# One transfer for all rows of a batch's sums, inverses and shifts, in a kernel of two attentions behind a two-layer network

## The chip, the cores and the metric

The program runs on one core of one Trainium2 chip. The metric is the device time of one execution in microseconds (us), and three executions of the kernel before were timed. A profiled execution, recorded by the hardware profiler, gives every instruction's start and duration; all rows below come from that one. The engines are TensorE (PE, with PEld for its weight loads), VectorE (DVE), ScalarE (ACT), GpSimd (POOL) and SyncE (SP), which only waits and issues DMA transfers. Sixteen DMA engines move the data.

## What is computed

The input x is 16 x 256 x 128 (batch, position, feature). Four blocks follow one another, each as `x = layernorm(x + block(x))`:

```python
x = _layernorm(x + _L0_attn_ref(x, ...))   # linear recurrence over positions and an MLP
x = _layernorm(x + _L0_ffn_ref(x, ...))    # 8 experts, the 2 best of each token
x = _layernorm(x + _L1_attn_ref(x, ...))   # attention, 16 heads of 8, called L below
x = _layernorm(x + _L1_ffn_ref(x, ...))    # 4 experts that are attentions, the 2 best of each token, called E below
```

What concerns us are the two attentions. Both are softmax attentions over 256 positions:

```python
attn = softmax(einsum("bhqd,bhkd->bhqk", q, k) * scale)
out = einsum("bhqk,bhkd->bhqd", attn, v)
```

In E each expert attends only among its own tokens, and its result is weighted by the token's share.

## The kernel before, in words

The kernel is one program in which every engine has its own list of instructions, written out by hand, and semaphores tie them. `program_order` lays down one order of steps for all engines. First come the recurrence and the experts of the first layer, and then, from about 500 us, the attentions: periods `r`, one per batch, of 24 slots `i` each. In period r the scores and products of E for batch r are computed, and beside them parts of other batches: the maxima of E for batch r+1 from slot 14, L for batch r+2 in slots 0 to 7, the projection of E's output of batch r-2 in slots 2 and 6. Each engine runs its slots in order, so an instruction that waits holds up all behind it on that engine.

A tile of 128 partitions holds 4 groups (`J = 4`) of 32 rows (`ROW = 32`), one group per head. For L a group is split again in two halves of 16 rows (`PACK`). Three kinds of small transfers move single rows of such a tile; SP issues them all, in `attention_sync`:

- **Row sums.** The product of probabilities and values has a row of ones among the values, so one row in each group of `o_e` (two, one per choice of expert) and of `o_l` (two) holds the softmax sums. `rows_of_sums` moves them to `sums_e` (L1108, 8 transfers) and `sums_l` (L1112, 8 transfers), spread over all 128 partitions so that VectorE's reciprocal (L1590, L1615) is short.
- **Inverses.** The reciprocals go to DRAM, to `scratch_e` (L1124) and `scratch_l` (L1152), and from there back, each row to all partitions of its group: `on_e` (L1141, 4 transfers of 32 partitions x 8 KB, 1 MB in all) and `on_l` (L1157, 8 transfers of 16 partitions x 2 KB). GpSimd multiplies `o_e` by `on_e` (L1274, four products in slots 9 to 12) and `o_l` by `on_l` (L1307, slot 16). `scratch_e` has a line for each group, with both choices in it.
- **Shifts.** The negated maxima, transposed by TensorE and copied by ScalarE to `shiftT_e` and `shiftT_l`, go to one row of each group of the queries: `q_high` (L1130, 4 transfers, in slots 4 and 9) and `qT` (L1164, 4 transfers).

What is around them: GpSimd rounds the queries and keys of the next batch to half precision between its products (`round_q`, L1190, in slots 11, 14, 17 and 22; `round_k`, L1201, in slots 12, 15, 20 and 0 of the next period). TensorE's maxima of the next batch (`max_scores`, matmuls `ps<-k_high,q_high` in L1663) wait for the first of each. The transfer of `on_e` (slot 7 of SP) waits until TensorE has projected the batch before from the old `on_e` (`E.out_ps`, slot 6).

Of the kernel before, what the change touches and what calls it, by code (L numbers as in the profile page):

```python
# [7 lines left out]
F32 = mybir.dt.float32  # L8
# [6 lines left out]
B, S, D = 16, 256, 128  # L15
# [209 lines left out]
def program(nc, a, out):  # L225
    with ExitStack() as ctx:
# [777 lines left out]
        with ExitStack() as ph:  # L1004
# [40 lines left out]
            on_e = sb2("on_e", [P, CHOICES, G, S])  # L1045
            scratch_e = nc.dram_tensor("scratch_e", [J, CHOICES * G * S], F32).ap()
            scratch_l = nc.dram_tensor("scratch_l", [2 * J, 2 * S], F32).ap()
# [53 lines left out]
            def attention_sync(sp):  # L1101
                def rows_of_sums(b, kind):

                    for j in range(J):
                        if kind is E:
                            for c in range(CHOICES):
                                row, to = ROW * j + 3 * HD * c, ROW * j + 16 * c
                                sp.dma_start(sums_e[to:to + 16, :], o_e[row:row + 1, c, :, :]).then_inc(E.sums_landed, DMA)  # L1108
                        else:
                            for c in range(2):  # L1110
                                row = ROW * j + PACK * c
                                sp.dma_start(sums_l[row:row + PACK, :], o_l[row:row + 1, :, :]).then_inc(L.sums_landed, DMA)  # L1112

                def slot(r, i):
                    if i == 2 and through_memory(r - 1):
                        b = r - 1
                        sp.wait_ge(E.o_ready, G * (b + 1))
                        rows_of_sums(b, E)
                    if i == 5 and through_memory(r - 1):
                        b = r - 1  # L1120
                        sp.wait_ge(E.inverse_ready, b + 1)
                        if b > 0:
                            sp.wait_ge(E.inverse_landed, J * DMA * b)
                        sp.dma_start(scratch_e.rearrange("j (c x) -> (j c) x", x=64), inverse_e[:]).then_inc(E.inverse_stored, DMA)  # L1124
                    if i in (4, 9) and valid(r):
                        b, part = r, i // 9
                        sp.wait_ge(E.shiftT_ready, 2 * b + part + 1)
                        for j in range(J):
                            row = ROW * j + SHIFT_E
                            sp.dma_start(q_high[row:row + 1, b % 2, 2 * part:2 * part + 2], shiftT_e[2 * j:2 * j + 2, :])\  # L1130
                              .then_inc(E.shift_landed, DMA)
                    if i == 10 and valid(r + 2):
                        sp.wait_ge(L.o_ready, 2 * (r + 3))
                        rows_of_sums(r + 2, L)
# [12 lines left out]
                    if i == 13 and valid(r + 2):  # L1147
                        b = r + 2
                        sp.wait_ge(L.inverse_ready, b + 1)
                        if b > 0:  # L1150
                            sp.wait_ge(L.inverse_landed, 2 * J * DMA * b)
                        sp.dma_start(scratch_l.rearrange("j (c x) -> (j c) x", x=32), inverse_l[:]).then_inc(L.inverse_stored, DMA)  # L1152
                        if b > 0:
                            sp.wait_ge(L.out_ps, b)
                        sp.wait_ge(L.inverse_stored, DMA * (b + 1))
                        for j in range(2 * J):
                            sp.dma_start(on_l[PACK * j:PACK * (j + 1)].rearrange("p c s -> p (c s)"),  # L1157
                                         scratch_l[j].partition_broadcast(PACK)).then_inc(L.inverse_landed, DMA)
                    if i == 17 and valid(r + 3):
                        b = r + 3  # L1160
                        sp.wait_ge(L.shiftT_ready, b + 1)
                        for j in range(J):
                            row = ROW * j + SHIFT_L
                            sp.dma_start(qT[row:row + 1, b % 2], shiftT_l[G * j:G * (j + 1), :]).then_inc(L.shift_landed, DMA)  # L1164

                return slot

            def attention_gpsimd(pool):
# [52 lines left out]
                def slot(r, i):  # L1221
# [48 lines left out]
                    if i in (9, 10, 11, 12) and through_memory(b):  # L1270
                        g = i - 9
                        if g == 0:
                            pool.wait_ge(E.inverse_landed, J * DMA * (b + 1))
                        pool.tensor_tensor(on_e[:, :, g], o_e[:, :, g], on_e[:, :, g], ALU.mult).then_inc(E.on_ready, 1)  # L1274
# [30 lines left out]
                    if i == 16 and valid(b):  # L1305
                        pool.wait_ge(L.inverse_landed, 2 * J * DMA * (b + 1))
                        pool.tensor_tensor(on_l[:], o_l[:], on_l[:], ALU.mult).then_inc(L.on_ready, 1)  # L1307
# [7 lines left out]
            def attention_scalar(act):  # L1315
# [41 lines left out]
                def slot(r, i):  # L1357
# [64 lines left out]
                    if i in (4, 9) and valid(b):  # L1422
                        part = i // 9
                        act.wait_ge(E.shiftT_ps, 2 * b + part + 1)
                        if 2 * b + part > 0:
                            act.wait_ge(E.shift_landed, J * DMA * (2 * b + part))
                        act.copy(shiftT_e[:], x0[0:H // 2, :]).then_inc(E.shiftT_ready, 1)
                    b = r + 3
                    if i == 17 and valid(b):
                        act.wait_ge(L.shiftT_ps, b + 1)  # L1430
                        if b > 0:
                            act.wait_ge(L.shift_landed, J * DMA * b)
                        act.copy(shiftT_l[:], x0[0:H, 0:S]).then_inc(L.shiftT_ready, 1)
# [21 lines left out]
            def attention_vector(v):  # L1455
# [128 lines left out]
                def follow_ups(r, i):  # L1584
                    b = r - 1
                    if i == 4 and through_memory(b):
                        v.wait_ge(E.sums_landed, 2 * J * DMA * (b + 1))
                        if b > 0:
# [22 lines left out]
                    if i == 12 and valid(b):  # L1611
                        v.wait_ge(L.sums_landed, 2 * J * DMA * (b + 1))
                        if b > 0:
# [46 lines left out]
            def attention_tensor(pe, take):  # L1660
# [13 lines left out]
                def scores(r, i, c, n):  # L1674
# [5 lines left out]
                    if c == 0 and n == 0:  # L1680
                        if p == 0:
                            pe.wait_ge(kind.shift_landed, J * DMA * (2 * b + 1 if kind is E else b + 1))
                        if kind is E and p % PAIRS == 0:
                            pe.wait_ge(s.q_low_ready, G * b + blk + 1)
                            pe.wait_ge(s.k_low_ready, G * b + blk + 1)
                        if p == 8:
                            pe.wait_ge(E.shift_landed, J * DMA * (2 * b + 2))
                        take(i % 2, kind.probs_ready, kind.pairs * b + p + 1)
# [407 lines left out]
```

## Time and profile before

| what | value |
|---|---|
| timed runs (3), median | 1460.83 us (1459.84 to 1465.52) |
| the profiled execution, its own time | 1461.02 us |
| its span, first to last instruction | 1459.2 us |
| busy: TensorE, its weight loads | 1207.2 us (83%), 727.6 us (50%) |
| busy: VectorE, ScalarE, GpSimd | 964.8 us (66%), 731.8 us (50%), 663.0 us (45%) |
| DMA, queue of SP and ACT | 65240 packets, 77.18 MB, 18.3% of 16 engines |
| mean granted clock of TensorE | 0.890 |

The span is what the rows divide; the 1.8 us between span and time lie around it. Busy shares are means over a program of different stages, so they don't say what one transfer is worth. For that a period of the attentions is read by itself: in which order SP issues, when a transfer lands, and which engine waited for it.

### The profile page before, as it was taken

To read this page: it belongs to the slowest core of one execution; us is meant where nothing else is said; L and a number is where in the kernel's file an instruction comes from. 1 tells how busy PE (TensorE), PEld (TensorE's weight loads), DVE (VectorE), ACT (ScalarE), POOL (GpSimd) and SP (SyncE) were. 2 spreads that over 40 slices of the span, in tenths; PEclk is the share of its full clock that TensorE was granted. 3 is DMA by queue.
4 is the path that set the end of the run, shared out by engine and by line. 5 is a ranking of instruction groups with operands and counts; after the bars stand their busy time and mean duration, and the time that the engine had idled before them with its cause. 6 is when DMAs were issued, how large, how long until landed. Compare 5 with 4: busy or idle time off the path is not lost.

```text
span 1459.2 us, 30569 instructions
## 1 busy us (share of the span) xinstructions
PE 1207.2 (83%) x11664; PEld 727.6 (50%) x11664; DVE 964.8 (66%) x2280; ACT 731.8 (50%) x1244; POOL 663.0 (45%) x1054
## 2 busy tenths in 40 slices
PE   5877785667658789999998988899899988998885
PEld 2554574555224344555545554555455555555443
DVE  4789432345368887777776778777777767757534
ACT  3654332224332566565665656566565655653531
POOL 3367333743467254464543636346364433443430
PEclk7999799788575899999998999999999999998978
DMA  9800465642110001001020110201101011110110
GB/s 342 341 23 33 136 190 164 179 145 87 27 27 23 6 6 41 24 22 37 9 45 3 43 32 14 44 4 42 33 14 41 5 44 24 22 43 5 34 36 8
DMA packets 69480, 87.52 MB, mean 60 GB/s; under 512 B 22062, under 2 KB 54104, under 8 KB 65880
## 3 DMA queue, kind: packets, MB, share of 16 engines
q1 hardware_dynamic: 65240, 77.18, 18.3%
q0 software_dynamic: 4096, 8.40, 2.0%
q8 instruction: 94, 1.54, 0.5%
q14 instruction: 50, 0.41, 0.1%
HBM read 52.16 MB, written 32.21 MB: 58 GB/s over the span
## 4 chain that ended last, share of the span: by engine, by line
PE 43%; DVE 27%; ACT 7%; POOL 7%; issue 6%; SPq 6%; DMA 3%; DVEq 0%; ACTq 0%; POOLq 0%
PE ps L1663 19%; DVE mneg_e L1478 8%; PE ps L1741 7%; PE ps L840 4%; PE ps L1764 3%; PE ps L936 3%; DVE mneg_l L1478 3%; POOL gathered L544 2%; SPq L1112 2%; PE ps L949 2%; SPq L1108 2%; DVE q L1533 1%; PE ps L1879 1%; PE ps L1761 1%; DVE equal L1504 1%
## 5 line engine op out<-in xcount | busy, mean ns | idle before, releaser
L1321 ACT ACTIVATE probs<-ps 128x1024 f32<-128x1024 f32 x384 | 389.9, 1024 | 251.2 <-PE ps L1663 249.8
L1478 DVE TENSOR_REDUCE mneg_e<-ps 128x2 f32<-128x512 f32 x512 | 337.3, 685 | 62.3 <-PE ps L1663 59.7
L1663 PE MATMUL ps<-k_high,q_high 32*128 32x256 f16 x1024 | 163.9, 285 | 50.2 <-DVE mneg_e L1478 42.9
L1478 DVE TENSOR_REDUCE mneg_l<-ps 128x2 f32<-128x512 f32 x256 | 167.5, 682 | 46.1 <-PE ps L1663 43.3
L1741 PE MATMUL ps<-probs,v_e 128*32 128x256 f32 x2048 | 140.9, 394 | 8.1 <-ACT v_e L1346 4.7
L1663 PE MATMUL ps<-q_high,k_high 32*128 32x256 f16 x1024 | 141.8, 277 | 4.0 <-ACT probs L1321 3.3
L1663 PE MATMUL ps<-q_low,k_high 32*128 32x256 f16 x1024 | 141.0, 274 | 0.0
L1663 PE MATMUL ps<-q_high,k_low 32*128 32x256 f16 x1024 | 140.2, 273 | 0.0
L1663 PEld LDWEIGHTS ps<-k_high,q_high 32*128 32x128 f16 x1024 | 54.3, 93 | 96.1 <-DVE mneg_e L1478 63.5
L1274 POOL TENSOR_TENSOR on_e<-o_e,on_e 128x512 f32<-128x512 f32 x60 | 75.6, 1272 | 58.1 <-DMA on_e<-scratch_e 58.1
L1663 PE MATMUL ps<-kT,qT 32*128 32x256 f16 x512 | 74.5, 282 | 33.1 <-DVE mneg_e L1478 16.1
L1201 POOL CAST k_high<-k 128x512 f16<-128x512 f32 x64 | 39.4, 615 | 132.7 <-ACT k L1337 132.7
L1533 DVE SCALAR_TENSOR_TENSOR q<-ps,bq,pick 128x256 f32<-128x256 f32 x128 | 55.7, 477 | 56.8 <-PE ps L1663 36.1
L527 POOL DMA_INDIRECT by_expert<-x_all,places x64 | 64.2, 1002 | 57.2 <-DVE places L781 40.9
L1663 PEld LDWEIGHTS ps<-q_high,k_high 32*128 32x128 f16 x1024 | 48.6, 93 | 77.4 <-issue 49.6
L1741 PEld LDWEIGHTS ps<-probs,v_e 128*32 128x32 f32 x2048 | 54.2, 111 | 61.8 <-issue 22.3
L1268 POOL CAST routeT<-routeT 21x256 f16<-21x256 f32 x16 | 6.2, 387 | 172.9 <-ACT routeT L1409 172.9
L1663 PE MATMUL ps<-wo,on_e 128*128 128x128 f32 x480 | 84.5, 348 | 0.0
L1663 PEld LDWEIGHTS ps<-wo,on_e 128*128 128x128 f32 x480 | 77.7, 254 | 4.0 <-issue 0.8
L544 POOL DMA_INDIRECT gathered<-by_expert,places x64 | 62.6, 979 | 36.9 <-DMA by_expert<-y_tokens 18.4
L1663 PE MATMUL ps<-x5T,wq 128*128 128x256 f32 x256 | 74.3, 414 | 4.6 <-ACT k L1337 3.9
L1764 PE MATMUL ps<-x5T,wk 128*128 128x256 f32 x256 | 75.2, 422 | 0.0
(245 smaller groups left out, 2524.7 us busy)
## 6 DMA issues: line engine op xcount, KB each, us to landing
by_expert<-expert_w SPq DMA_DIRECT2D x12, 1536.0 KB, 14.4
expert_w<-in_expert_w SPq DMA_DIRECT2D x48, 321.0 KB, 3.7
on_e<-scratch_e SPq DMA_DIRECT2D x60, 256.0 KB, 4.8
tokens<-by_expert SPq DMA_DIRECT2D x48, 128.0 KB, 2.8
by_expert<-y_tokens SPq DMA_DIRECT2D x48, 128.0 KB, 1.9
on_l<-scratch_l SPq DMA_DIRECT2D x128, 32.0 KB, 1.8
sums_l<-o_l SPq DMA_DIRECT2D x128, 2.0 KB
q_high<-shiftT_e SPq DMA_DIRECT2D x128, 2.0 KB
```

Source lines behind the costliest of these rows:

```text
L527: pool.indirect_dma_start(by_expert[g], bass.IndirectOffsetOnAxis(ap=places[:, n, at:at + 1], axis=0), x_all[:, at, :], None).then_inc(z.s ...
L544: pool.indirect_dma_start(gathered[:, k % 2, n, t, :], None, by_expert[g], bass.IndirectOffsetOnAxis(ap=places[:, n, k * CT + t:k * CT + t ...
L840: return pe.matmul(o, l, r, start=start, stop=stop)
L936: last = pe.matmul(out_bank[:, at:at + D], h_moe[:, q % 2, k, at:at + P], expert_w[:, q % 3, j, (HB + k) * P:(HB + k + 1) * P], start=k == ...
L1201: pool.tensor_copy(k_high[:, b % 2, g], k32[:, g % 2]).then_inc(s.k16_ready, 1)
L1274: pool.tensor_tensor(on_e[:, :, g], o_e[:, :, g], on_e[:, :, g], ALU.mult).then_inc(E.on_ready, 1)
L1321: act.activation(probs[:, probs_slot(r, i)].rearrange("p j s -> p (j s)"), s_banks(i).rearrange("p j s -> p (j s)"), ACT.Exp, scale=0.5 if ...
L1478: v.tensor_reduce(to, tiles(max_bank(k)), axis=AX, op=ALU.max, negate=True).then_inc(kind.max_used, 1)
L1533: last = v.scalar_tensor_tensor(q32[:, g % 2, c, :], x0[:, c * S:(c + 1) * S], bq[:, c, g:g + 1], pick[:, c, :], ALU.add, ALU.mult)
L1663: return pe.matmul(o, l, r, start=start, stop=stop)
L1741: last = pe.matmul(x1[ROW * j:ROW * (j + 1), to * S:(to + 1) * S], values, probs[:, probs_slot(r, first + 2 * t + j // 2), j % 2, c * S:(c ...
L1764: last = pe.matmul(x0[:, c * S:(c + 1) * S], wk[:, c, g, :], x5T[:, b % 2], start=False, stop=True, skip_group_check=True)
```

## The change

One transfer takes the place of one per row. The sums of E go in two transfers (one per choice) instead of eight, those of L in one instead of eight; the shifts of E and of L in one instead of four; `on_l` is written by one transfer instead of eight, and `on_e` by two (one per choice) instead of four (one per group). For the latter the table in DRAM is turned round: `scratch_e` has the choice outermost and then the group. The counts that the semaphores are compared with follow. The diff, cut to its core:

```diff
-            scratch_e = nc.dram_tensor("scratch_e", [J, CHOICES * G * S], F32).ap()
+            scratch_e = nc.dram_tensor("scratch_e", [CHOICES, J, G * S], F32).ap()
...
-                    for j in range(J):
-                        if kind is E:
-                            for c in range(CHOICES):
-                                row, to = ROW * j + 3 * HD * c, ROW * j + 16 * c
-                                sp.dma_start(sums_e[to:to + 16, :], o_e[row:row + 1, c, :, :]).then_inc(E.sums_landed, DMA)
-                        else:
-                            for c in range(2):
-                                row = ROW * j + PACK * c
-                                sp.dma_start(sums_l[row:row + PACK, :], o_l[row:row + 1, :, :]).then_inc(L.sums_landed, DMA)
+                    if kind is E:
+                        for c in range(CHOICES):
+                            sp.dma_start(sums_e[c * P // 2:(c + 1) * P // 2, :],
+                                         o_e[3 * HD * c:P:ROW, c].rearrange("j g s -> j (g s)")).then_inc(E.sums_landed, DMA)
+                    else:
+                        sp.dma_start(sums_l[:], o_l[0:P:PACK].rearrange("j c s -> j (c s)")).then_inc(L.sums_landed, DMA)
...
-                        sp.dma_start(scratch_e.rearrange("j (c x) -> (j c) x", x=64), inverse_e[:]).then_inc(E.inverse_stored, DMA)
+                        sp.dma_start(scratch_e.rearrange("c j (p x) -> (c j p) x", x=64), inverse_e[:]).then_inc(E.inverse_stored, DMA)
...
-                        for j in range(J):
-                            row = ROW * j + SHIFT_E
-                            sp.dma_start(q_high[row:row + 1, b % 2, 2 * part:2 * part + 2], shiftT_e[2 * j:2 * j + 2, :])\
-                              .then_inc(E.shift_landed, DMA)
+                        sp.dma_start(q_high[SHIFT_E:P:ROW, b % 2, 2 * part:2 * part + 2].rearrange("j g c s -> j (g c s)"), shiftT_e[:])\
+                          .then_inc(E.shift_landed, DMA)
...
-                        for j in range(J):
-                            sp.dma_start(on_e[ROW * j:ROW * (j + 1)].rearrange("p c g s -> p (c g s)"),
-                                         scratch_e[j].partition_broadcast(ROW)).then_inc(E.inverse_landed, DMA)
+                        for c in range(CHOICES):
+                            sp.dma_start(on_e[:, c].rearrange("p g s -> p (g s)"),
+                                         scratch_e[c].unsqueeze(1).broadcast_to([J, ROW, G * S])).then_inc(E.inverse_landed, DMA)
...
-                        for j in range(2 * J):
-                            sp.dma_start(on_l[PACK * j:PACK * (j + 1)].rearrange("p c s -> p (c s)"),
-                                         scratch_l[j].partition_broadcast(PACK)).then_inc(L.inverse_landed, DMA)
+                        sp.dma_start(on_l[:].rearrange("p c s -> p (c s)"),
+                                     scratch_l.unsqueeze(1).broadcast_to([2 * J, PACK, 2 * S])).then_inc(L.inverse_landed, DMA)
...
-                        for j in range(J):
-                            row = ROW * j + SHIFT_L
-                            sp.dma_start(qT[row:row + 1, b % 2], shiftT_l[G * j:G * (j + 1), :]).then_inc(L.shift_landed, DMA)
+                        sp.dma_start(qT[SHIFT_L:P:ROW, b % 2].rearrange("j g s -> j (g s)"), shiftT_l[:]).then_inc(L.shift_landed, DMA)
```

## Rows read from the trace of the kernel before

**Rows 1.** The page, part 4: chain that ended last, by engine, by line.

```profile
PE 43%; DVE 27%; ACT 7%; POOL 7%; issue 6%; SPq 6%; DMA 3%; DVEq 0%; ACTq 0%; POOLq 0%
PE ps L1663 19%; DVE mneg_e L1478 8%; PE ps L1741 7%; PE ps L840 4%; PE ps L1764 3%; PE ps L936 3%; DVE mneg_l L1478 3%; POOL gathered L544 2%; SPq L1112 2%; PE ps L949 2%; SPq L1108 2%; DVE q L1533 1%; PE ps L1879 1%; PE ps L1761 1%; DVE equal L1504 1%
```

**Rows 2.** Timeline of SP, one period: start, duration in us, line, transfer, count.

```profile
987.55 1.70 SPq L1141 DMA_DIRECT2D on_e<-scratch_e  x4
992.63 2.38 SPq L1130 DMA_DIRECT2D q_high<-shiftT_e  x4
995.06 4.99 SPq L1112 DMA_DIRECT2D sums_l<-o_l  x8
...
1003.11 4.33 SPq L1157 DMA_DIRECT2D on_l<-scratch_l  x8
1011.31 2.59 SPq L1164 DMA_DIRECT2D qT<-shiftT_l  x4
1036.29 4.99 SPq L1108 DMA_DIRECT2D sums_e<-o_e  x8
```

**Rows 3.** Waits of SP's queue: us in total, times, longest us.

```profile
SPq L1141 <- PE ps L1663: 41.1, 13, 5.9
```

**Rows 4.** Waits of all engines, two rows: us in total, times, longest us.

```profile
POOL on_e L1274 <- DMA on_e<-scratch_e: 58.1, 15, 5.5
...
DVE inverse_l L1615 <- DMA sums_l<-o_l: 28.5, 14, 6.0
```

**Rows 5.** Chain that ended last, 355 to 440 us: start, us, what.

```profile
389.62 2.35 DMA sums_l<-o_l
...
396.98 1.78 DMA on_l<-scratch_l
```

**Rows 6.** DMA packets in windows: on_e (6.2 us), shift, sums_e, loads (1.4 us).

```profile
DMA packets 201, 1.07 MB, mean 172 GB/s; under 512 B 68, under 2 KB 72, under 8 KB 72
q1 hardware_dynamic: 200, 1.05, 74.4%
...
DMA packets 4, 0.00 MB, mean 3 GB/s; under 512 B 2, under 2 KB 4, under 8 KB 4
...
DMA packets 32, 0.00 MB, mean 12 GB/s; under 512 B 32, under 2 KB 32, under 8 KB 32
...
DMA packets 155, 0.57 MB, mean 407 GB/s; under 512 B 16, under 2 KB 16, under 8 KB 155
q1 hardware_dynamic: 155, 0.57, 99.3%
```

**Rows 7.** Timeline of GpSimd, four periods: start, us, instruction, idle before and releaser.

```profile
566.26 0.61 POOL L1201 CAST k_high<-k 128x512 f16<-128x512 f32 x1 [0.17 <-ACT k L1337]
...
994.53 2.49 POOL L1274 TENSOR_TENSOR on_e<-o_e,on_e 128x512 f32<-128x512 f32 x2 [3.61 <-DMA on_e<-scratch_e]
...
998.75 0.61 POOL L1201 CAST k_high<-k 128x512 f16<-128x512 f32 x1
...
1007.60 0.64 POOL L1201 CAST k_high<-k 128x512 f16<-128x512 f32 x1 [2.43 <-ACT k L1337]
...
1247.84 0.61 POOL L1201 CAST k_high<-k 128x512 f16<-128x512 f32 x1
...
1305.15 0.61 POOL L1201 CAST k_high<-k 128x512 f16<-128x512 f32 x1
```

**Rows 8.** Timeline of TensorE, the first maxima of the next batch, same periods.

```profile
571.15 0.27 PE L1663 MATMUL ps<-k_high,q_high 32*128 32x256 f16 x1 [0.58 <-DVE mneg_l L1478]
...
1002.28 0.26 PE L1663 MATMUL ps<-k_high,q_high 32*128 32x256 f16 x1
...
1252.04 0.26 PE L1663 MATMUL ps<-k_high,q_high 32*128 32x256 f16 x1 [1.88 <-DVE mneg_l L1478]
...
1305.86 0.26 PE L1663 MATMUL ps<-k_high,q_high 32*128 32x256 f16 x1 [0.30 <-issue]
```

**Rows 9.** Timeline of VectorE in the last period but one.

```profile
1307.57 0.68 DVE L1478 TENSOR_REDUCE mneg_e<-ps 128x2 f32<-128x512 f32 x1
```

More of the change, by code:

```diff
@@ L1117, in slot @@
                         sp.wait_ge(E.o_ready, G * (b + 1))
-                        rows_of_sums(b, E)
+                        rows_of_sums(E)
                     if i == 5 and through_memory(r - 1):
@@ L1122, in slot @@
                         if b > 0:
-                            sp.wait_ge(E.inverse_landed, J * DMA * b)
-                        sp.dma_start(scratch_e.rearrange("j (c x) -> (j c) x", x=64), inverse_e[:]).then_inc(E.inverse_stored, DMA)
+                            sp.wait_ge(E.inverse_landed, CHOICES * DMA * b)
+                        sp.dma_start(scratch_e.rearrange("c j (p x) -> (c j p) x", x=64), inverse_e[:]).then_inc(E.inverse_stored, DMA)
                     if i in (4, 9) and valid(r):
@@ L1150, in slot @@
                         if b > 0:
-                            sp.wait_ge(L.inverse_landed, 2 * J * DMA * b)
+                            sp.wait_ge(L.inverse_landed, DMA * b)
                         sp.dma_start(scratch_l.rearrange("j (c x) -> (j c) x", x=32), inverse_l[:]).then_inc(L.inverse_stored, DMA)
@@ L1272, in slot @@
                         if g == 0:
-                            pool.wait_ge(E.inverse_landed, J * DMA * (b + 1))
+                            pool.wait_ge(E.inverse_landed, CHOICES * DMA * (b + 1))
                         pool.tensor_tensor(on_e[:, :, g], o_e[:, :, g], on_e[:, :, g], ALU.mult).then_inc(E.on_ready, 1)
@@ L1305, in slot @@
                     if i == 16 and valid(b):
-                        pool.wait_ge(L.inverse_landed, 2 * J * DMA * (b + 1))
+                        pool.wait_ge(L.inverse_landed, DMA * (b + 1))
                         pool.tensor_tensor(on_l[:], o_l[:], on_l[:], ALU.mult).then_inc(L.on_ready, 1)
@@ L1425, in slot @@
                         if 2 * b + part > 0:
-                            act.wait_ge(E.shift_landed, J * DMA * (2 * b + part))
+                            act.wait_ge(E.shift_landed, DMA * (2 * b + part))
                         act.copy(shiftT_e[:], x0[0:H // 2, :]).then_inc(E.shiftT_ready, 1)
@@ L1431, in slot @@
                         if b > 0:
-                            act.wait_ge(L.shift_landed, J * DMA * b)
+                            act.wait_ge(L.shift_landed, DMA * b)
                         act.copy(shiftT_l[:], x0[0:H, 0:S]).then_inc(L.shiftT_ready, 1)
@@ L1586, in follow_ups @@
                     if i == 4 and through_memory(b):
-                        v.wait_ge(E.sums_landed, 2 * J * DMA * (b + 1))
+                        v.wait_ge(E.sums_landed, CHOICES * DMA * (b + 1))
                         if b > 0:
@@ L1611, in follow_ups @@
                     if i == 12 and valid(b):
-                        v.wait_ge(L.sums_landed, 2 * J * DMA * (b + 1))
+                        v.wait_ge(L.sums_landed, DMA * (b + 1))
                         if b > 0:
@@ L1681, in scores @@
                         if p == 0:
-                            pe.wait_ge(kind.shift_landed, J * DMA * (2 * b + 1 if kind is E else b + 1))
+                            pe.wait_ge(kind.shift_landed, DMA * (2 * b + 1 if kind is E else b + 1))
                         if kind is E and p % PAIRS == 0:
@@ L1686, in scores @@
                         if p == 8:
-                            pe.wait_ge(E.shift_landed, J * DMA * (2 * b + 2))
+                            pe.wait_ge(E.shift_landed, DMA * (2 * b + 2))
                         take(i % 2, kind.probs_ready, kind.pairs * b + p + 1)
```

4 lines of the change are left out of this document (2 added, 2 removed).

## The prediction, written before the changed kernel ran

> **What bounds the kernel now.** I read the chain that ended last first [rows 1]. TensorE holds 43% of it and VectorE 27%, most of that in scores (L1663) and in the maxima behind them; SP's issuing (SPq) has 6% and landings (DMA) 3%, 0.09 x 1459 = 131 us together, startup and experts included. Of the lines that the change touches, only two stand by name: L1112 (row sums of the first attention, L) and L1108 (those of the second, E), 2% each. From about 500 us on the program is a row of nearly equal periods of some 61 us, one per batch. SP's queue in one of them [rows 2] shows what is to be merged: eight sums transfers take 4.99 us to issue, four shifts 2.4 to 2.6 us, eight on_l 4.33 us, four on_e 1.70 us. The waits say who cares. SP itself waits 41.1 us in 13 periods at L1141 for TensorE to be done with the old on_e [rows 3], so the table of E goes out at TensorE's time, not at SP's. GpSimd then waits 58.1 us in 15 periods for that table, and VectorE 28.5 us in 14 for the sums of L [rows 4]. Two landings matter, then: sums_l, and on_e.
>
> **Issues that go away.** A sums transfer costs 4.99/8 = 0.62 us of issuing, an on_l one 0.54, a shift 0.6, an on_e one 0.42 [rows 2]. Each is about as dear with 2 rows (a shift) as with 16 (sums), so I take one merged transfer at one old price; were its price to grow with its rows, only a gain below would shrink. Sums of L: 8 to 1, 4.4 us earlier. Sums of E: 8 to 2, 3.7 us. on_l: 8 to 1, 3.8 us. Shifts: 4 to 1, 1.9 us, three times a period. on_e: 4 to 2, 0.8 us. What of this lies on the path?
> - *Sums of E and scratch_e*: the reciprocal comes to its turn in VectorE's order after the maxima; it is no row of the waits worth naming, and behind it on_e waits for TensorE anyway [rows 3]. I take 2 us over the run, bounds 0 and 6.
> - *Sums of L*: at most the 28.5 us of VectorE's wait [rows 4], 2 us a period. Only if they land earlier, which the next part decides.
> - *Before the first E batch* no on_e is in flight, and there the chain runs straight through the last sums_l and the last on_l of a set [rows 5]. Merged they save at most 4.4 + 3.8 us by the prices above, less some 2 us since one larger transfer moves more at once: 6 us, once (bounds 0 and 9).
> - The shifts land ahead of their use in the middle periods; nothing for them.
>
> **The transfer that changes its shape: on_e.** Before, four transfers of 32 rows of 8 KB, each row read from one line of DRAM; after, two whose target is 128 partitions of 4 KB and whose source is 4 lines, each repeated 32 times. On how many DMA engines does that run? Rows tell how transfers are dealt out now: each engine that takes part ends with a small packet. One shift transfer of 2 rows leaves 4 packets, 2 of them small: 2 engines. Two sums transfers of 16 rows leave 32, 16 each: 16 engines. The on_e window has 68 small packets, less 4 of two shifts beside it 64, or 16 for each of the four [rows 6]. So the outer count of the shape sets the engines, up to 16. The merged on_e has an outer count of 128 on one side and 4 on the other, a case the trace does not hold: bounds 4 and 16. I take 4, since the source's 4 lines with their repeats can't be walked as 16 equal shares in one outer step, and since the 2-row shift was held to its source's count too.
> The Trainium skill ("DMA: Bandwidth & Descriptors", section "Why a DMA increments its semaphore by 16 and not by 1") states that a transfer runs on the largest number of engines, at most 16, that divides the slowest dimension of both sides; by it 128 and 4 give 4, and the sum is the one below. The 2-row and 16-row counts agree; no run so far shows 4 against 128. Its section "Rules for kernel authors" also advises joining small transfers; by that alone the time would be that of rival B.
>
> **What 4 engines cost.** Now the 128 packets of 8 KB keep the engines at 74.4% of 6.2 us [rows 6], 4.6 us if all were full; with the ragged end I take 4.8 us. One busy engine moves, in the load phase with 4 KB packets, 407 GB/s / 16 / 0.993 = 25.6 GB/s [rows 6]. Four move 102.5 GB/s: 1.05 MB / 102.5 = 10.2 us. So on_e lands 10.2 - 4.8 = about 5.4 us later (issuing one transfer less saves nothing, as the engines are the limit). Bounds: 0 with 16 engines; and with the slower rate of the present on_e (1.05 MB / 4.6 us / 16 = 14 GB/s an engine) 18.5 us, 14 us later. I stay near the load's rate: the 14 GB/s come at 16 engines on one line, a sum of 228 GB/s, and four engines stay under half of that.
>
> **Who waits for it.** GpSimd's order at L1274 is: two products of on_e, q_high, a product, k_high, a product. The table is issued at 987.55 [rows 2], the first product starts at 994.53, k_high ends at 999.36 [rows 7], and TensorE uses q_high and k_high of the next batch from 1002.28 [rows 8]: a cover of 2.9 us. In 12 of the 14 periods that have such a successor the cover is 2.8 to 4.3 us; the first is 571.15 - 566.87 = 4.3, the last 1252.04 - 1248.45 = 3.6 [rows 7, 8], their sum 41.8 us. In the last two TensorE starts 0.1 us after k_high (1305.86 after 1305.76 in the first of them), but VectorE takes up its result only at 1307.57, so I count 1.6 us of cover each [rows 7 to 9]. With 5.4 us of delay TensorE, whose program is in order, stalls 12 x 5.4 - 41.8 = 23 us in the twelve and 2 x 3.8 = 7.6 us in the two: 31 us. After it GpSimd soon is in step again: 8 us behind k_high it waited 2.4 us for the next k anyway [rows 7]. The merged sums of L queue behind on_e on the same engines, so they land near the old time, and TensorE's new wait covers VectorE's there: nothing of the 28.5 us is counted.
>
> **The sum.** The profiled execution took 1461.0 us (span 1459.2 and 1.8 around it), the median of the three runs 1460.8, so no correction. 1461.0 - 6 (first L batch) - 2 (sums of E) + 31 = **1484 us**, 1.6% slower.
>
> **Rivals.**
> - *A, the forecast: four engines, late table.* Where the delay is 5 to 8 us, 1478 to 1520 us (each us more costs 14). Chance 0.60.
> - *B, on_e keeps 16 engines.* Then it lands as now, and the merged sums pay: 6 + 2 us as above, and of VectorE's 28.5 us about a third, 9 us, as L1112's 2% of 1459 us are some six sets of 4.99 us [rows 1, 2] in 16 periods: 1444 us; at most all 28.5, 1424. For it speaks the target's 128 rows, against it the 2-row shift, which spread no further than its source. Chance 0.18.
> - *C, four engines, but the cover holds.* The point is a delay under 3.5 us, the mean cover of the twelve; above that the change loses. If the present on_e is held by its one line and the new one not, or TensorE's next batch comes later anyway, stall and gains cancel: 1455 to 1468 us. Chance 0.15.
> - *D, four engines at 14 GB/s each.* 14 us later: 12 x 14 - 42 + 2 x 12.4 = 151 us, about 1604 us. Chance 0.07.
>
> **How the numbers follow.** A change under 0.5% (1453.7 to 1468.3) is about what a measurement of this kernel can't tell from none. Faster: B but for a little, and a little of C, 0.17. Same: most of C and edges of A and B, 0.17. Slower: A and D, 0.66. The range takes in B's likeliest value and A's slower end, 1442 to 1520, and leaves out D and the far end of B.
>
> **What would show it.** Right: the packets of on_e at a quarter of the DMA engines for about 10 us; GpSimd's wait for on_e near 9 us a period instead of 3.9; a new wait of TensorE for GpSimd's k_high (or q_high), some 2 us a period; SP's sums at one or two issues of 0.6 us; VectorE's wait for sums_l hardly less. Wrong: a DMA share near 1 in that window (B), no wait of TensorE for GpSimd (C). It would also be wrong if TensorE's stall makes its granted clock fall more often than now, which isn't in the sum.

## The result, and the profile after

The changed kernel takes 1523.84 us (median of 10 runs; 1511.35 to 1526.67) where the kernel before, run beside it, takes 1461.75 (10 runs; 1453.22 to 1467.30): a ratio of 1.0408, 95% interval 1.0374 to 1.0443. It is slower, as forecast, but by 62 us and not by 23, and the time lies 4 us above the range. The profiled execution took 1518.79 us; its span is 1516.9 us. Lines of the code behind the change are 8 lower than before (L1663 is L1655), those in SP's part 2 to 8 lower: the issue of on_e is L1136.

The chain that ended last, by engine and by line:

```profile
PE 39%; DVE 25%; DMA 13%; POOL 10%; issue 7%; ACT 5%; SPq 1%; DVEq 0%; ACTq 0%; POOLq 0%
PE ps L1655 17%; DMA on_e<-scratch_e 11%; DVE mneg_e L1470 9%; PE ps L1733 6%; PE ps L840 5%; PE ps L1756 3%; POOL on_e L1266 3%; PE ps L936 2%; POOL gathered L544 2%; PE ps L949 2%; DVE mneg_l L1470 1%; PE ps L1871 1%; POOL q_low L1187 1%; DVE equal L1496 1%; ACT h_moe L631 1%
```

Against [rows 1], SP's issuing fell from 6% to 1%: the merging did what it says. But landings rose from 3% to 13%, and a line that was not there before, the landing of on_e, is now second with 11%. Timeline of SP in one period (columns as in [rows 2]):

```profile
1010.02 1.10 SPq L1136 DMA_DIRECT2D on_e<-scratch_e  x2
1015.10 0.56 SPq L1125 DMA_DIRECT2D q_high<-shiftT_e  x1
1016.65 0.63 SPq L1109 DMA_DIRECT2D sums_l<-o_l  x1
...
1026.01 0.60 SPq L1151 DMA_DIRECT2D on_l<-scratch_l  x1
1040.85 0.57 SPq L1156 DMA_DIRECT2D qT<-shiftT_l  x1
1067.42 1.16 SPq L1106 DMA_DIRECT2D sums_e<-o_e  x2
```

Each merged transfer costs 0.55 to 0.65 us of issuing, whatever it carries, the price that the prediction took; the rows of one period, some 23.4 us of issuing with all its shifts, became 5.2 (q_high's row counted twice). The chain between 1005 and 1032 us (start, us, what) shows what it bought:

```profile
1010.02 0.53 SPq L1136
...
1010.60 13.18 DMA on_e<-scratch_e
...
1023.85 2.48 POOL on_e L1266 x2
1026.33 0.56 POOL q_high L1182
1026.89 1.23 POOL on_e L1266
1028.11 0.56 POOL k_high L1193
...
1028.77 0.61 PE ps L1655 x5
```

GpSimd's first product starts 13.83 us after the issue (6.98 before [rows 2, 7]); q_high and k_high stand behind it in GpSimd's order, and TensorE starts the next batch's maxima 0.1 us after k_high. Before, k_high was done 2.9 us ahead of TensorE [rows 7, 8]. TensorE's row in the changed kernel, with its idle time and releaser:

```profile
1028.77 0.36 PE L1655 MATMUL ps<-k_high,q_high 32*128 32x256 f16 x1 [3.98 <-POOL k_high L1193]
```

Waits (us in total, times, longest), to be read against [rows 3, 4]:

```profile
POOL on_e L1266 <- DMA on_e<-scratch_e: 147.9, 15, 10.5
...
SPq L1136 <- PE ps L1655: 61.9, 14, 5.1
...
PE ps L1655 <- issue: 31.1, 9, 5.8
...
PE ps L1655 <- POOL k_high L1193: 19.4, 5, 4.0
...
DVE inverse_l L1607 <- DMA sums_l<-o_l: 18.0, 12, 6.1
```

GpSimd's wait is 9.9 us a period instead of 3.9. TensorE's new wait stands in two rows, since nine of the 14 periods have theirs put down to "issue", five to k_high: 50.5 us together. Before, TensorE was idle 6.4 us at the same 14 places. And three windows of DMA work while on_e lands. Their columns are start:end, length, then busy us and number of instructions of TensorE, its weight loads, VectorE, ScalarE and GpSimd, then TensorE's granted clock (1.00 being its 2.4 GHz level and 0.50 its 1.2 GHz level), the DMA share and GB/s:

```profile
1011.00:1013.00 2.00, 1.83 (x23) 0.69 (x25) 1.97 (x8) 1.46 (x3) 1.04 (x3) 1.00 0.23 76
1013.00:1015.00 2.00, 2.00 (x36) 1.03 (x28) 1.17 (x3) 2.00 (x4) 0.31 (x2) 1.00 0.24 76
...
1020.00:1023.00 3.00, 2.90 (x40) 1.14 (x34) 2.62 (x5) 2.21 (x4) 0.00 (x0) 1.00 0.25 93
```

A share of 0.235 of 16 is four engines (74.4% before [rows 6]). In the first two windows 76 GB/s over 3.76 engines is 20 GB/s an engine; in the third, where on_e's second transfer runs, it is 93 / (0.25 x 16) = 23. Over all packets of on_e in the 15 periods an engine moves 24 GB/s as a mean, and from the first packet to the last it takes 11.2 us; before, it was 14 GB/s and 5.2 us. The Trainium skill ("DMA: Bandwidth & Descriptors", section "Rules for kernel authors") warns that an outermost dimension of c < 16, a broadcast of c copies for instance, confines a transfer to at most c engines; the trace agrees, with c = 4.

**Where the 58 us of span come from.** The periods can be cut at two points that both profiles show, the issue of on_e and TensorE's first maxima behind it. In the 14 periods with a successor, the stretches from the issue to the maxima sum to 207.9 us before and 253.1 after: +45.2. Those from the maxima to the next issue sum to 637.6 and 663.6: +26.0. The first on_e was issued at 554.2 us before and at 540.4 after: -13.8. From the last issue to the end it is +0.3. Together +57.7, the difference of the spans. The 26 us lie in stretches in which TensorE waits for little that is new: it is busy 23.0 us longer there (597.2 against 574.2) and idle some 3 us longer. One of them in both kernels, from the first maxima to the next issue of on_e, before and then after:

```profile
1002.28:1049.60 47.32, 42.48 (x474) 25.17 (x475) 35.30 (x76) 28.04 (x40) 20.95 (x37) 0.93 0.04 9
```

```profile
1028.77:1080.65 51.88, 45.87 (x472) 25.75 (x475) 36.46 (x73) 28.22 (x40) 23.12 (x39) 0.85 0.01 3
```

The same 470-odd matmuls take 3.4 us more of TensorE at a clock of 0.85 instead of 0.93. A clock of 0.85 made of the two levels is the lower one for 0.30 of 51.88 us, 15.6 us; 0.93 is 6.6 us of 47.32. Summed over the 14 stretches, the lower level holds 89 us before and 141 after, and half of the 52 us more is 26. The probe (experiment 9) leaves the changed kernel's periods as they are and so executes them once more: 257.8 us from the issues to the maxima (+49.9), 656.5 in the stretches behind (+18.9), 125 at the lower level (half of the 36 more is 18). So the stall is 45 to 50 us and the clock 19 to 26, and their sum, 71.2 and 68.8 us, is known better than either. Three-microsecond windows of the changed kernel behind the stall:

```profile
1023.00:1026.00 3.00, 1.78 (x18) 0.99 (x14) 1.84 (x5) 0.44 (x2) 2.15 (x2) 1.00 0.06 13
1026.00:1029.00 3.00, 0.23 (x6) 0.16 (x6) 0.43 (x1) 0.00 (x0) 3.00 (x5) 0.74 0.23 87
1029.00:1032.00 3.00, 3.00 (x30) 1.36 (x24) 1.39 (x2) 1.02 (x1) 3.00 (x4) 0.50 0.03 5
1032.00:1035.00 3.00, 3.00 (x24) 1.80 (x22) 1.71 (x3) 2.04 (x2) 1.13 (x3) 0.62 0.00 0
1035.00:1038.00 3.00, 2.57 (x31) 1.50 (x30) 2.42 (x5) 1.75 (x3) 1.86 (x2) 1.00 0.00 0
```

While TensorE stands still (busy 0.23 of 3 us) the clock falls, and the first work of the next batch runs at 1.2 GHz. So the theory to test is: **the merged on_e runs on four engines, its late landing stalls TensorE through GpSimd's order, and the stall lowers the clock behind it.** Rivals: what is slow is another part of the change (L's merged transfers, the turned table), or TensorE is late for a reason of its own and the clock is an accident of the execution.

### The profile page after: what moved, and what is told of

It reads as the page before. It is cut to its first block, busy times and chain, and to the rows that moved or that the text cites. A ratio compares the mean times of both kernels' runs of the same rounds, so it can differ in the third digit from the quotient of the medians.

```text
span 1516.9 us, 30081 instructions
## 1 busy us (share of the span) xinstructions
PE 1226.9 (81%) x11664; PEld 734.9 (48%) x11664; DVE 973.1 (64%) x2280; ACT 731.9 (48%) x1244; POOL 661.0 (44%) x1054
## 4 chain that ended last, share of the span: by engine, by line
PE 39%; DVE 25%; DMA 13%; POOL 10%; issue 7%; ACT 5%; SPq 1%; DVEq 0%; ACTq 0%; POOLq 0%
PE ps L1655 17%; DMA on_e<-scratch_e 11%; DVE mneg_e L1470 9%; PE ps L1733 6%; PE ps L840 5%; PE ps L1756 3%; POOL on_e L1266 3%; PE ps L936 2%; POOL gathered L544 2%; PE ps L949 2%; DVE mneg_l L1470 1%; PE ps L1871 1%; POOL q_low L1187 1%; DVE equal L1496 1%; ACT h_moe L631 1%
## 5 line engine op out<-in xcount | busy, mean ns | idle before, releaser
L1655 PE MATMUL ps<-k_high,q_high 32*128 32x256 f16 x1024 | 166.1, 291 | 99.1 <-DVE mneg_e L1470 47.4
L1733 PE MATMUL ps<-probs,v_e 128*32 128x256 f32 x2048 | 150.2, 415 | 8.8 <-ACT v_e L1338 4.7
L1655 PE MATMUL ps<-q_high,k_high 32*128 32x256 f16 x1024 | 142.9, 279 | 3.9 <-ACT probs L1313 3.8
L1655 PE MATMUL ps<-q_low,k_high 32*128 32x256 f16 x1024 | 143.6, 279 | 0.0
L1655 PE MATMUL ps<-q_high,k_low 32*128 32x256 f16 x1024 | 143.1, 278 | 0.0
L1655 PEld LDWEIGHTS ps<-k_high,q_high 32*128 32x128 f16 x1024 | 54.5, 93 | 144.3 <-DVE mneg_e L1470 70.2
L1655 PE MATMUL ps<-kT,qT 32*128 32x256 f16 x512 | 73.8, 280 | 30.3 <-DVE mneg_l L1470 15.8
L1655 PEld LDWEIGHTS ps<-q_high,k_high 32*128 32x128 f16 x1024 | 49.0, 93 | 78.9 <-issue 51.6
L1655 PE MATMUL ps<-wo,on_e 128*128 128x128 f32 x480 | 81.5, 339 | 0.0
L1655 PE MATMUL ps<-x5T,wq 128*128 128x256 f32 x256 | 73.7, 411 | 4.7 <-ACT k L1329 3.9
L1655 PEld LDWEIGHTS ps<-wo,on_e 128*128 128x128 f32 x480 | 74.8, 246 | 4.1 <-issue 0.9
```

Of the source, the lines that this page charges most:

```text
L1655: return pe.matmul(o, l, r, start=start, stop=stop)
L1733: last = pe.matmul(x1[ROW * j:ROW * (j + 1), to * S:(to + 1) * S], values, probs[:, probs_slot(r, first + 2 * t + j // 2), j % 2, c * S:(c ...
```

## The experiments

**1. All merged but on_e.** The changed kernel with on_e as four transfers, one per group of 32 partitions, read from the turned table (here and below, `...` stands for lines left out, such as the counts that the semaphores are compared with):

```
-                        for c in range(CHOICES):
-                            sp.dma_start(on_e[:, c].rearrange("p g s -> p (g s)"),
-                                         scratch_e[c].unsqueeze(1).broadcast_to([J, ROW, G * S])).then_inc(E.inverse_landed, DMA)
+                        for j in range(J):
+                            sp.dma_start(on_e[ROW * j:ROW * (j + 1)].rearrange("p c g s -> p c (g s)"),
+                                         scratch_e[:, j].unsqueeze(0).broadcast_to([ROW, CHOICES, G * S])).then_inc(E.inverse_landed, DMA)
...
```

> The change with on_e alone undone in its shape: four transfers, one per group, 32 partitions each, from the turned table (two lines of 4 KB per partition). All other merged transfers stay. Theory (four DMA engines for the two merged on_e transfers, so GpSimd is late and TensorE stalls, and then its clock falls more often): on_e takes about 5 us again, TensorE's wait for k_high is gone, and only the gains stay: 14 us ahead of the first on_e and 0 to 9 us of sums_l, so 1438 to 1450 us. Rival (the merged small transfers, on 4 or 8 engines, or the turned table, are what costs): 1480 us or more.

Measured: 1441.65 us, 0.9816 of the kernel before (0.9738 to 0.9895). A window of its on_e, and its wait:

```profile
1039.40:1041.40 2.00, 2.00 (x37) 0.99 (x29) 1.17 (x3) 1.96 (x4) 0.20 (x1) 1.00 1.06 229
```

```profile
POOL on_e L1266 <- DMA on_e<-scratch_e: 58.9, 15, 4.7
```

All 16 engines, and the wait of before. The whole loss lies in the merging of on_e; the other parts together gain 1.8%. From the issues to the maxima it is 195.9 us, 12 less than before, so TensorE could start its maxima sooner with these parts merged, were the table there.

**2. Only on_e merged.** The kernel before with its on_e in two transfers, from the table as it was:

```
-                        for j in range(J):
-                            sp.dma_start(on_e[ROW * j:ROW * (j + 1)].rearrange("p c g s -> p (c g s)"),
-                                         scratch_e[j].partition_broadcast(ROW)).then_inc(E.inverse_landed, DMA)
+                        for c in range(CHOICES):
+                            sp.dma_start(on_e[:, c].rearrange("p g s -> p (g s)"),
+                                         scratch_e[:, c * G * S:(c + 1) * G * S].unsqueeze(1).broadcast_to([J, ROW, G * S])).then_inc(E.inverse_landed, DMA)
...
```

> The kernel before with one part of the change alone: on_e in two transfers, one per choice, from a table that is not turned; sums, shifts and on_l go row by row as before. Theory: the whole loss and none of the gain ahead of the first on_e, so 1525 to 1540 us. Rival (on_e costs only because the merged small transfers share its engines, or the loss needs the turned table): under 1490 us.

Measured: 1556.99 us, 1.0620 (1.0537 to 1.0703). The direction is the theory's, the size 17 us beyond it. Its waits:

```profile
POOL on_e L1274 <- DMA on_e<-scratch_e: 165.0, 15, 12.1
...
DVE inverse_l L1615 <- DMA sums_l<-o_l: 57.0, 14, 8.6
PE ps L1663 <- POOL k_high L1201: 52.2, 12, 6.0
```

GpSimd's first product comes 14.2 us after the issue, as a mean of the 15 periods, against 13.1 in the changed kernel and 7.0 before, and VectorE's wait for sums_l doubles [rows 4]. In this version the sums of L go out in eight transfers behind on_e; that they queue behind the slow on_e on shared engines is argued, not tried by itself. The loss is here without the turned table, and in experiment 1 the turned table is there without the loss, so the table has no part in it.

**3. Work in TensorE's gap.** The changed kernel with three matmuls of the identity, 1280 columns in all, in front of the wait for q_high and k_high; their results are overwritten:

```
+                        filled = m == 0 and through_memory(b - 2)
+                        if filled and t == 0:
+                            take(4 + k, kind.max_used, kind.steps * b + m + 1)
+                            for width in (512, 512, 256):
+                                mm(max_bank(k)[:, 0:width], ident[:], wv[:, 0:width])
...
-                    if t == 0:
+                    if t == 0 and not (kind is E and filled):
```

> The change, and TensorE is given 3.2 us of matmuls of no use (128x512, 128x512, 128x256, into the bank that the next maxima overwrite) just ahead of its wait for q_high and k_high, 14 times. If the part of the loss that lies outside the wait (26 us between the maxima and the next on_e issue) comes from TensorE's granted clock, which falls after the idle time: less time at the low level, 1490 to 1502 us although work was added. Rival (that part is GpSimd's lateness in the rest of the period): 1515 to 1530 us.

Measured: 1498.93 us, 1.0200 (1.0118 to 1.0282). The stall itself stays (issue to maxima 258.2 us in the 14 periods, 253.1 without the fill), but the stretches behind it sum to 634.9 us instead of 663.6, with 72 us at the lower level instead of 141. The window of the gap, the one behind it, and a long stretch as above:

```profile
1014.00:1017.00 3.00, 2.20 (x16) 0.90 (x17) 0.45 (x1) 0.00 (x0) 3.00 (x5) 1.00 0.14 42
1017.00:1020.00 3.00, 2.66 (x46) 1.64 (x44) 2.40 (x4) 2.41 (x3) 3.00 (x4) 1.00 0.12 46
...
1016.63:1063.27 46.64, 40.88 (x472) 24.28 (x475) 35.36 (x73) 27.94 (x40) 23.12 (x39) 0.96 0.03 8
```

With the gap filled the clock stays at 2.4 GHz in both windows, and the stretches are as short as before although nothing lands earlier. Where the stall is gone by other means (experiments 1, 4 and 5 with 4 copies), the stretches hold 84, 70 and 74 us at the lower level. So the clock is a consequence of the stall, not an accident. The sum is not exact: half of the 70 us less is 35 and the stretches fell by 28.7, so some 6 us of other time came in, whose cause is not shown.

**4. The products behind the rounding.** The changed kernel, on_e still on four engines, with GpSimd's four products three slots later, behind q_high and k_high of the next batch:

```
-                    if i in (9, 10, 11, 12) and through_memory(b):
-                        g = i - 9
+                    if i in (12, 13, 14, 15) and through_memory(b):
+                        g = i - 12
```

> The change, and GpSimd makes its four products of on_e in slots 12 to 15 instead of 9 to 12, behind the rounding of the first q and k of the next batch. on_e still takes as long. Theory (TensorE stalls because k_high stands behind on_e in GpSimd's order): that wait goes, TensorE idles less, 1440 to 1455 us. Rival (the late table costs by itself, through VectorE's o_e or the sums of L that queue behind it): 1490 us or more.

Measured: 1449.14 us, 0.9851 (0.9761 to 0.9940). Issue to maxima falls to 206.3 us, the stretches behind to 638.8. Nearly the whole loss goes once k_high does not stand behind the slow table: the path is table, GpSimd's order, k_high, TensorE. But the slow table still costs something. Experiment 8 has the same order with on_e on 16 engines and takes 1438.42 us; from the first to the last issue of on_e it needs 835.2 us where this version needs 845.1. A wait that differs is VectorE's for the sums of L, here and then in experiment 8:

```profile
DVE inverse_l L1607 <- DMA sums_l<-o_l: 21.6, 12, 6.4
```

```profile
DVE inverse_l L1607 <- DMA sums_l<-o_l: 0.5, 1, 0.5
```

So the late on_e also keeps the sums of L from landing early. This rests on one profile of each, and the four runs here spread from 1438 to 1456 us.

**5. Each engine a line of its own.** The merged on_e in two transfers as changed, but the table holds each line several times, so that the source's outer count is 8 or 16 instead of 4 (shown for 4 copies):

```
-            scratch_e = nc.dram_tensor("scratch_e", [CHOICES, J, G * S], F32).ap()
+            COPIES = 4
+            scratch_e = nc.dram_tensor("scratch_e", [CHOICES * J, COPIES, G * S], F32).ap()
...
-                        sp.dma_start(scratch_e.rearrange("c j (p x) -> (c j p) x", x=64), inverse_e[:]).then_inc(E.inverse_stored, DMA)
+                        for k in range(COPIES):
+                            sp.dma_start(scratch_e[:, k], inverse_e[:]).then_inc(E.inverse_stored, DMA)
...
+                            lines = scratch_e[J * c:J * (c + 1)].rearrange("j k x -> (j k) x")
...
-                                         scratch_e[c].unsqueeze(1).broadcast_to([J, ROW, G * S])).then_inc(E.inverse_landed, DMA)
+                                         lines.unsqueeze(1).broadcast_to([J * COPIES, ROW // COPIES, G * S])).then_inc(E.inverse_landed, DMA)
```

> The change, still with two transfers of 128 partitions for on_e, but each line of the table stands four times in DRAM (four stores instead of one, 3 x 0.33 us more of SP), so that the source's outer count is 16 instead of 4. Theory (the outer count sets the engines): a share near 1 of the 16 engines, on_e lands 6 us earlier than in the change, no wait of TensorE for k_high: 1438 to 1450 us. Rival (two transfers of 512 KB or 128 partitions are slow whatever the source's count): 1505 us or more.

> As the one with four copies, but with two: outer count 8. Theory: eight engines, a DMA share near 0.5, and at 20 to 25 GB/s an engine 5.1 to 6.6 us of transfer, so 0 to 1.5 us later than with 16 engines, which the cover of 2.8 to 4.3 us hides: 1438 to 1455 us. Rival (the loss grows evenly with the time of the transfer, with no cover): half of the change's loss over the run with on_e by group, 1475 to 1485 us.

Measured: with 4 copies 1439.11 us, 0.9859 (0.9827 to 0.9891), with 2 copies 1468.32 us, 1.0054 (1.0024 to 1.0085). A window of on_e with 4 copies, then with 2:

```profile
1040.60:1042.60 2.00, 2.00 (x34) 1.11 (x36) 1.16 (x3) 2.00 (x4) 0.47 (x2) 1.00 1.03 227
```

```profile
1048.80:1050.80 2.00, 2.00 (x36) 1.03 (x28) 1.17 (x3) 2.00 (x4) 0.24 (x2) 1.00 0.51 117
```

An outer count of 16 gives 16 engines, 8 gives 8: the count of the source sets them, with the same two transfers and the same 128 partitions on the other side. The version with 2 copies missed its expectation, because its eight engines move only 117 / (0.51 x 16) = 14 GB/s each in this window (15 over all of on_e's packets, 8.6 us from first to last), not the 20 to 25 that the expectation assumed; the four of the changed kernel move 24. GpSimd's product comes 11.1 us after the issue, 4.2 us later than with 4 copies, where TensorE's mean cover in the first twelve periods is 2.4 us, so some of the stall stays (issue to maxima 224.7 us against 196.1). The clock does not fall more than before: 76 us at the lower level, and the stretches sum to 639.5 us.

**6. What the other parts gain.** L's sums and on_l alone merged in the kernel before; and E's sums, all shifts and the turned table without L's, with on_e in four transfers as in experiment 1. The first:

```
-                            for c in range(2):
-                                row = ROW * j + PACK * c
-                                sp.dma_start(sums_l[row:row + PACK, :], o_l[row:row + 1, :, :]).then_inc(L.sums_landed, DMA)
+                            if j == 0:
+                                sp.dma_start(sums_l[:], o_l[0:P:PACK].rearrange("j c s -> j (c s)")).then_inc(L.sums_landed, DMA)
...
-                        for j in range(2 * J):
-                            sp.dma_start(on_l[PACK * j:PACK * (j + 1)].rearrange("p c s -> p (c s)"),
-                                         scratch_l[j].partition_broadcast(PACK)).then_inc(L.inverse_landed, DMA)
+                        sp.dma_start(on_l[:].rearrange("p c s -> p (c s)"),
+                                     scratch_l.unsqueeze(1).broadcast_to([2 * J, PACK, 2 * S])).then_inc(L.inverse_landed, DMA)
```

The second is experiment 1 with these two put back:

```
-                        sp.dma_start(sums_l[:], o_l[0:P:PACK].rearrange("j c s -> j (c s)")).then_inc(L.sums_landed, DMA)
+                        for j in range(2 * J):
+                            sp.dma_start(sums_l[PACK * j:PACK * (j + 1), :], o_l[PACK * j:PACK * j + 1, :, :]).then_inc(L.sums_landed, DMA)
...
```

> The kernel before with the sums of L and on_l merged, 8 transfers to 1 each, and nothing else. If the gain is in L (14 us ahead of the first on_e, and VectorE's 28.5 us of waiting for sums_l in the periods): 1440 to 1452 us. If it comes from the shifts and the sums of E: 1458 us or more.

> E's sums and all shifts merged and the table turned round, on_e as four transfers on 16 engines, L's sums and on_l as before in eight each. If the gains of the parts add up, this is the version with on_e by groups (1442 us) less L's part (6 us): 1444 to 1452 us, and the first on_e is issued some 6 us ahead of the 551 us that merging L alone gave. Rival (E's sums and the shifts are hidden anyway): 1455 to 1462 us.

Measured: L alone 1454.43 us, 0.9957 (0.9921 to 0.9993), just short of what was expected; the others 1442.70 us, 0.9882 (0.9829 to 0.9934), better than expected. From the first to the last issue of on_e it is 845.6 us before, 841.1 with L merged, 839.1 with the others and 839.8 with all of experiment 1, so inside the periods the parts don't add up: they gain 4.5 and 6.5 us, and 5.8 together, by one profile of each.

**7. The kernel before once more.** Unchanged, for a second profile.

> The kernel before once more, for a second profile. Its first on_e went out at 554.2 us; a version that differs from it only behind that point had it at 547.9. If that is scatter between executions, this one has it anywhere from 546 to 556 us, and the same 1453 to 1467 us in all; if the 554.2 is its own, it comes again within 1 us.

Measured: 1448.78 us, and the first on_e at 541.84:

```profile
541.84 1.24 SPq L1141 DMA_DIRECT2D on_e<-scratch_e  x3
```

The expectation was too narrow. The same kernel issued its first on_e at 554.2 and at 541.8 us; from there to the last issue it took 845.6 both times. So two executions of this kernel differ by 12 us ahead of the periods and by less than 0.1 us inside them. The changed kernel's two, its own and the probe's, differ by 2.3 us inside them (916.7 and 914.4). The -13.8 us of the split above is no gain that one profile can show.

**8. Both cures.** The edits of experiments 1 and 4 together.

> The change with on_e by group (16 engines) and with GpSimd's products of on_e in slots 12 to 15 behind k_high. With 16 engines TensorE has a cover of about 3 us already and does not wait for k_high, so the later products bring nothing: 1436 to 1446 us. If GpSimd's order still holds TensorE up there, in the last two periods above all: 1425 to 1435 us.

Measured: 1438.42 us, 0.9850 (0.9822 to 0.9878). That overlaps with experiment 1: with 16 engines there is little or nothing left for the later products to hide. The four fastest versions, all with on_e on 16 engines (experiment 1, 5 with 4 copies, 6 without L, and this one), take 1438 to 1443 us and beat both kernels; their intervals overlap.

**9. The rate of an engine by itself.** Behind the last output of the changed kernel, x being its input seen as one row:

```
+def repeated(n):
+    return lambda x: x.rearrange("(n r x) -> n r x", n=n, x=G * S)[:, 0].unsqueeze(1).broadcast_to([n, P // n, G * S])
+def different(n):
+    return lambda x: x.rearrange("(n r x) -> n r x", n=n, x=G * S)[:, 0:P // n]
...
+PROBES = [kind(n) for n in (4, 8, 16) for kind in (repeated, different)]
...
+                for lines in PROBES:
+                    sp.dma_start(on_e[:, 0].rearrange("p g s -> p (g s)"), lines(x)).then_inc(y_stored[0], DMA)
+                    landed += DMA
+                    sp.wait_ge(y_stored[0], landed)
```

> The changed kernel with six more transfers behind its last output, one at a time, each 128 lines of 4 KB to the 128 partitions of on_e and waited for: the source's outer count 4, 8 and 16, each once with one line of DRAM repeated for all partitions of a count and once with a line of its own for each partition. The time of the whole kernel is longer by these six (some 35 to 45 us) and says nothing else. Theory (the repeated line is what holds an engine below the 25.6 GB/s of the loads): 4, 8 and 16 engines with repeated lines at some 20, 15 and 14 GB/s each, so 6.6, 4.4 and 2.3 us of packets; with lines of their own 25 GB/s each, 5.1, 2.6 and 1.3 us. Rival (the target or the sum of the engines holds them): repeated and own lines take the same time at each count.

Measured: 1548.66 us in one run. From the last issue of the table to the end it is 94.0 us instead of 59.8, so the six take 34 us. One window for each of them, in order: outer count 4 repeated and own lines, 8 repeated and own, 16 repeated and own (last columns: DMA share, GB/s):

```profile
1510.00:1516.50 6.50, 0.00 (x0) 0.00 (x0) 0.00 (x0) 0.00 (x0) 0.00 (x0) 0.50 0.22 81
1517.50:1524.50 7.00, 0.00 (x0) 0.00 (x0) 0.00 (x0) 0.00 (x0) 0.00 (x0) 0.50 0.21 75
1525.50:1530.50 5.00, 0.00 (x0) 0.00 (x0) 0.00 (x0) 0.00 (x0) 0.00 (x0) 0.50 0.40 105
1531.50:1536.50 5.00, 0.00 (x0) 0.00 (x0) 0.00 (x0) 0.00 (x0) 0.00 (x0) 0.50 0.33 105
1537.50:1541.50 4.00, 0.00 (x0) 0.00 (x0) 0.00 (x0) 0.00 (x0) 0.00 (x0) 0.50 0.50 131
1542.00:1546.00 4.00, 0.00 (x0) 0.00 (x0) 0.00 (x0) 0.00 (x0) 0.00 (x0) 0.50 0.53 131
```

GB/s over share x 16 is the rate of a busy engine: 23 and 22 for four engines, 16 and 20 for eight, 16 and 15 for sixteen. The theory that reading one line again and again holds an engine back falls at 4 and at 16, where lines of their own are no faster; at 8 they are faster by a fifth. The rate falls with the number of engines that take part, in the running kernel too: 24, 15 and 15 GB/s for 4, 8 and 16, on repeated lines, over all of on_e's packets. Each probe is one transfer.

## Why the prediction missed, point by point

- **Issues that go away: right in price, the gain not shown.** 0.55 to 0.65 us for each merged transfer, and SP's share of the chain falls to 1%. The 6 us ahead of the first E batch can't be told from scatter in one profile: eight profiles with every other part merged have the first on_e at 541.1 us on average (538.6 to 543.5), three with those parts as before at 548.0 (541.8 to 554.2). The 6.8 us between the means fit, but the scatter is as large. The true gain there may be larger: experiment 1 is 22.6 us under the median of the kernel before that ran beside it (1464.27 us), and only 5.8 us of that is found inside the periods. Where the rest lies stays open. The 2 us for the sums of E were not measured by themselves.
- **The outer count sets the engines, and 4 is what the merged on_e gets: right**, shown by the shares 0.235, 0.51 and 1.03 for counts 4, 8 and 16. Rival B stood on the target's 128 rows, and these did not help. One reading on the way was wrong: one sums transfer alone leaves 32 packets, 16 of 256 bytes and 16 of 4, not two together; its 16 engines stand.
- **What 4 engines cost: right in kind, 0.7 us too small.** Forecast 10.2 - 4.8 = 5.4 us, from 25.6 GB/s an engine. Measured, as means of 15 periods, 11.2 us from first packet to last against 5.2, at 24 GB/s an engine, and a first product 13.1 - 7.0 = 6.1 us later. The load's rate was a good row to take, a little high; rival D's 14 GB/s did not come.
- **Who waits for it: right in place, 31 us against 45.2.** In the twelve periods with cover the stall is 33.7 us where 23 were forecast, and 12 x 6.1 - 41.8 gives 31.4, so the form of the sum holds and the delay was most of what was off. In the last two it is 5.5 and 6.1 us where 3.8 each was forecast: the 1.6 us of cover that I gave VectorE's first maxima there did not exist.
- **The sum: this is the step that failed most.** It counted a stall of TensorE at its own length. The clock, named last among what would make it wrong and set at nothing, costs 26.0 us more (18.9 in the probe's execution); that it follows the stall is shown by experiment 3. The stall itself, 45 us and not 31, is the rest of the miss. With the measured stall and clock the sum reads 1461.0 - 6 - 2 + 45 + 26 = 1524 us. That this is the median to the microsecond is luck: the profiled execution took 1518.8, and the 6 and the 2 were not measured.
- **VectorE's wait for sums_l "hardly less": partly wrong.** 18.0 us against 28.5 [rows 4], and with on_e on 16 engines and L merged 0.5 us of it is left (experiment 1), while on_e on 4 engines leaves 21.6 even where TensorE hardly stalls (experiment 4). That the merged sums wait for the slow table, as was said, fits this.
- **SP's wait for the old on_e** rose from 41.1 us [rows 3] (33.4 in the second execution of that kernel) to 61.9: with fewer issues SP comes earlier to a point that TensorE's time sets. Issues saved ahead of it are lost there, and so the parts that work gain 1.2 to 1.8% and not the 18 us a period that SP no longer spends in issuing.

## What to carry to other kernels

Before merging transfers, look at the outer count of both sides: a merged transfer that walks few source lines may use fewer engines than the pieces did, and that can cost far more than the issues saved. If the merge is still wanted, split so that the outer count stays at 16, or keep the slow landing from standing ahead of what the busiest engine needs. And count a new stall of TensorE with the work behind it that runs at the lower clock, not by its length alone. When two profiles are set against each other, cut both at points that they share: here the way to the first on_e differed by 12 us between executions of one kernel, which is more than what any part gained inside the periods.

## What the runs showed of the hardware that was not expected

TensorE was idle 50.5 us ahead of its first maxima in 14 periods (6.4 before), some 3.6 us each, and that cost another 26 us through the granted clock (141 us at 1.2 GHz instead of 89; in a second execution 55.3 us idle, 125 at 1.2 GHz and 19 us). The smaller stall of experiment 5 with 2 copies (23.7 us idle) cost nothing of it (76 us). And an engine's rate on this transfer depends on how many take part: 22 to 23 GB/s with four, 16 to 20 with eight, 15 to 16 with sixteen, with nothing beside it, and 24, 15 and 15 in the running kernel, though the loads' 16 engines reach 25.6 each [rows 6]. Why is open; the length of a transfer, its ends and the target were not told apart.
